# Shared rows stored straight to the output, biases picked on chip, values transposed beside attention

## The edit

It does several things. Records lose the transposed values (from five parts of 256 columns to four; the first phase stores three of them, 3 KB a row, where it stored four); TensorE transposes the values of a tile from its loaded record, at the end of the unit before the tile's, into the bank that also takes the transposed rows. The copy of x into the output is gone: the shared expert's result is added to x in `res`, with its bias, and ScalarE's queue stores each unit's rows to the output; attention alone is then written into `res` and added a sequence at a time, as before, but issued ahead of that unit's weight splits. The first-layer biases of all experts are loaded once, and VectorE picks those of each unit into `b1u`. The loads of a tile are issued ahead of the turned rows and the high halves of the gelu, instead of behind them.

```diff
-R_KV, R_Q, R_V, R_P, REC = 0, 2 * D, 3 * D, 4 * D, 5 * D
+R_KV, R_Q, R_P, REC = 0, 2 * D, 3 * D, 4 * D
...
                     sp.dma_start(b1f[:, :], b1[0]).then_inc(small_in, 16)
+                    sp.dma_start(b1e[:, :, :], b1[1:NE + 1].rearrange("e p k -> p e k")).then_inc(small_in, 16)
                     sp.dma_start(b2f[:, :], b2[0:1, :].broadcast_to([P, D])).then_inc(small_in, 16)
...
                 sp.wait_ge(q_copied, KD * (j + 1))
-                sp.wait_ge(vT_copied, KD * (j + 1))
...
-                sp.wait_ge(gelu_done, KF * done)
-                sp.dma_start(b1f[:, :], b1[e]).then_inc(b1_in, 16)
...
-            pool.dma_start(out[:, :], x[:, :]).then_inc(out_cleared, 16)
...
                 if tile_of(i) is not None:
                     attention(tile_of(i))
+                b, c = divmod(i - A0 - 1, NC)
+                if c == 0 and 1 <= b <= B:
+                    add_sequence(b - 1)
...
                 if i == NS + 1:
-                    pool.wait_ge(out_cleared, 16)
-                b, c = divmod(i - A0 - 1, NC)
-                if c == 0 and 1 <= b <= B:
-                    add_sequence(b - 1)
+                    pool.wait_ge(own_stored, 16 * NS)
...
-                for a in range(KD):
-                    act.wait_ge(vT_ps, KD * j + a + 1)
-                    act.activation(recs[p][:, :, R_V + a * P:R_V + (a + 1) * P],
-                                   (ps_y, ps_s)[a][:, :].rearrange("p (c t) -> p c t", c=NC), ACT.Copy)\
-                        .then_inc(vT_copied, 1)
...
-                                   ACT.Gelu_apprx_tanh, bias=b1f[:, j:j + 1]).then_inc(gelu_done, 1)
+                                   ACT.Gelu_apprx_tanh, bias=b1f[:, j:j + 1] if i < NS else b1u[:, i - NS, j:j + 1])\
+                        .then_inc(gelu_done, 1)
...
-                act.activation(v_hi[:, :, :], rec[p][:, R_V:R_P].rearrange("p (a t) -> p a t", a=2), ACT.Copy)\
+                act.wait_ge(vT_ps, t + 1)
+                act.activation(v_hi[:, :, :], ps_x[:, 0:D].rearrange("p (a t) -> p a t", a=2), ACT.Copy)\
...
                 gelu(i)
+                if 2 <= i <= NS + 1:
+                    act.wait_ge(o_add, i - 1)
+                    act.dma_start(out_tiles[:, 2 * i - 4:2 * i - 2, :], res[:, 2 * i - 4:2 * i - 2, :])\
+                        .then_inc(own_stored, 16)
+                if tile_of(i + 1) is not None:
+                    load_tile(tile_of(i + 1))
                 if i + 1 < NU:
                     turned(i + 1)
                 gelu_high(i)
-                if tile_of(i + 1) is not None:
-                    load_tile(tile_of(i + 1))
...
-                pe.wait_ge(kv_copied, NC * (j + 1))
-                for a, bank in enumerate((ps_y, ps_s)):
-                    pe.wait_ge(q_copied, KD * j + a + 1)
-                    for c in range(NC):
-                        last = pe.transpose(bank[:, c * P:(c + 1) * P], recs[p][:, c, D + a * P:D + (a + 1) * P], ident)
-                    last.then_inc(vT_ps, 1)
...
                 wait(pe, xT_lo_ready, i)
+                if tile_of(i - 1) is not None:
+                    pe.wait_ge(qv_lo_ready, 3 * (tile_of(i - 1) + 1))
...
-                        if need is not None and (q, jj) == (0, 0):
-                            pe.wait_ge(b1_in, need)
...
+            def turn_values(t):
+                pe.wait_ge(rec_in[t % 2], 16 * (t // 2 + 1))
+                pe.wait_ge(xT_lo_ready, A0 + t + 1)
+                for a in range(2):
+                    last = pe.transpose(ps_x[:, a * P:(a + 1) * P], rec[t % 2][:, D + a * P:D + (a + 1) * P], ident)
+                last.then_inc(vT_ps, 1)
...
                 if t is not None:
                     outcome(t)
+                if tile_of(i + 1) is not None:
+                    turn_values(tile_of(i + 1))
...
                 if n == 0:
-                    dve.wait_ge(small_in, 64)
+                    dve.wait_ge(small_in, 80)
...
+            def biases():
+                each = r_te.unsqueeze(2).broadcast_to([P, NR, KF])
+                for e in range(NE):
+                    own = b1e[:, e:e + 1, :].broadcast_to([P, NR, KF])
+                    to = b1t if e else b1u
+                    then(dve.scalar_tensor_tensor(to[:, :, :], each, float(e + 1), own, ALU.is_equal, ALU.mult))
+                    if e:
+                        last = dve.tensor_tensor(b1u[:, :, :], b1u[:, :, :], b1t[:, :, :], ALU.add)
+                        if e < NE - 1:
+                            then(last)
+                last.then_inc(b1u_ready, 1)
...
                     own = res[:, 2 * i:2 * i + 2, :]
-                    dve.tensor_tensor(own, out2, bias, ALU.add).then_inc(o_add, 1)
+                    dve.tensor_tensor(own, own, bias, ALU.add).then_inc(own_biased, 1)
+                    dve.wait_ge(own_biased, i + 1)
+                    dve.wait_ge(o_ps, 4 * (i + 1))
+                    dve.tensor_tensor(own, own, out2, ALU.add).then_inc(o_add, 1)
...
                 dve.wait_ge(out_ps, t + 1)
-                dve.wait_ge(o_add, t // 2 + 1)
-                dve.tensor_tensor(res[:, t, :], res[:, t, :], ps_y[:, D:2 * D], ALU.add).then_inc(res_done, 1)
+                if t == 0:
+                    dve.wait_ge(own_stored, 16 * NS)
+                dve.tensor_copy(res[:, t, :], ps_y[:, D:2 * D]).then_inc(res_done, 1)
...
                 if i == 4:
                     place()
+                    dve.wait_ge(small_in, 80)
+                    biases()
```

More of the change, by code:

```diff
@@ L127, in layer_kernel @@
         b1f = sb("b1f", [P, KF])
+        b1e = sb("b1e", [P, NE, KF])
+        b1u = sb("b1u", [P, NR, KF])
+        b1t = sb("b1t", [P, NR, KF])
         b2f = sb("b2f", [P, D])
@@ L132, in layer_kernel @@
         rev = late[:, C_REV - C_TRI:C_REV - C_TRI + NE]
-        unit_no = late[0:1, C_TILE - C_TRI:C_TILE - C_TRI + NR]
+        unit_no = late[:, C_TILE - C_TRI:C_TILE - C_TRI + NR]
         rows_bc = sb("rows_bc", [P, R_ALL])
@@ L160, in layer_kernel @@
         wo_hi, wo_lo = (sb(n, [P, KD, D], F32R) for n in ("wo_hi", "wo_lo"))
-        recs = [mem[:, p * NC * 4 * D:(p + 1) * NC * 4 * D].rearrange("p (c w) -> p c w", c=NC) for p in range(2)]
+        recs = [mem[:, p * NC * REC:(p + 1) * NC * REC].rearrange("p (c w) -> p c w", c=NC)[:, :, 0:R_P] for p in range(2)]
         xn = [g_sb[:, 4 * p:4 * p + 4, :] for p in range(2)]
@@ L202, in layer_kernel @@
         xn_stored, rec_stored = sems("xn_stored0", "xn_stored1"), sems("rec_stored0", "rec_stored1")
-        kv_ps, kv_copied, lg_done, q_ps, q_copied, vT_ps, vT_copied = sems(
-            "kv_ps", "kv_copied", "lg_done", "q_ps", "q_copied", "vT_ps", "vT_copied")
+        kv_ps, kv_copied, lg_done, q_ps, q_copied, vT_ps = sems(
+            "kv_ps", "kv_copied", "lg_done", "q_ps", "q_copied", "vT_ps")
         sq_ready, ksum_done, n2_done = sems("sq_ready", "ksum_done", "n2_done")
-        pad_stored, out_cleared = sems("pad_stored", "out_cleared")
+        pad_stored, own_stored = sems("pad_stored", "own_stored")
         n2_ready, nrm_ready, z_ready, gates_ready, rho_ready, key_step, route = sems(
@@ L219, in layer_kernel @@
         d_cast, d_split = sems("d_cast", "d_split")
-        w_cast, w_split, b1_in, b2_in = sems("w_cast", "w_split", "b1_in", "b2_in")
+        w_cast, w_split, b1u_ready, b2_in = sems("w_cast", "w_split", "b1u_ready", "b2_in")
         w_in = [sem(f"w_in{q}") for q in range(PIECES)]
@@ L227, in layer_kernel @@
             "g_hi_ready", "g_lo_ready", "o_ps", "o_add", "y_ready", "added")
+        own_biased = sem("own_biased")
         rec_in, decays_in = sems("rec_in0", "rec_in1"), sems("decays_in0", "decays_in1")
@@ L408, in attention @@
                     wait(pool, y_ps, t)
-                    pool.tensor_tensor(qs[:, :], rec[p][:, R_Q:R_V], rec[p][:, R_P:REC], ALU.mult).then_inc(qs_ready, 1)
+                    pool.tensor_tensor(qs[:, :], rec[p][:, R_Q:R_P], rec[p][:, R_P:REC], ALU.mult).then_inc(qs_ready, 1)
                 if c < NC - 1:
@@ L589, in gelu @@
                 if i == 0:
-                    act.wait_ge(small_in, 64)
+                    act.wait_ge(small_in, 80)
                     for p in range(2):
                         act.wait_ge(xn_stored[p], 16 * (B // 2))
+                if i == NS:
+                    act.wait_ge(b1u_ready, 1)
                 for j in range(KF):
@@ L609, in features @@
                 wait(act, A_ps, t)
-                q2 = rec[p][:, R_Q:R_V].rearrange("p (a t) -> p a t", a=2)
+                q2 = rec[p][:, R_Q:R_P].rearrange("p (a t) -> p a t", a=2)
                 for o, m in enumerate((even, odd)):
                     act.activation(q_hi[:, :, o, :], q2, ACT.Copy, scale=m).then_inc(qv_hi_ready, 1)
-                act.activation(v_hi[:, :, :], rec[p][:, R_V:R_P].rearrange("p (a t) -> p a t", a=2), ACT.Copy)\
+                act.wait_ge(vT_ps, t + 1)
+                act.activation(v_hi[:, :, :], ps_x[:, 0:D].rearrange("p (a t) -> p a t", a=2), ACT.Copy)\
```

(27 more changed lines are left out.)

## The computation

```python
xn = layernorm(x)                                       # (8, 512, 256)
# attention: 16 heads of 16
q, k, v = (heads(xn @ W.T) for W in (Wq, Wk, Wv))
k = k / max(norm(k), 1e-12);  k_bar = k.mean(-1)
rho = (1 - sigmoid(Wl * k_bar + bl)) * sigmoid(Wg * k_bar + bg)
S = rho_t * S + (1 - rho_t) * outer(v_t, k_t)           # scan over t
y_t = q_t @ S
attn = ys @ Wo.T
# feed-forward, 1024 inner columns, every expert with its own b1, b2
ffn = lambda w1, b1, w2, b2: gelu(xn @ w1.T + b1) @ w2.T + b2
comb = normalised top-2 of softmax(xn @ router_w.T + router_b)
out = x + attn + ffn(shared) + sum_e comb[:, e] * ffn(expert e)
```

## Baseline

| | |
|---|---|
| median of 3 runs | 954.57 us (951.35 to 963.25) |
| profiled execution, its span | 954.39 us, 952.1 us |
| TensorE busy | 871.4 us (92%) |
| VectorE, ScalarE, GpSimd busy | 655.3, 447.1, 559.5 us |
| moved by transfers | 205.99 MB, 216 GB/s |

### One profiled run, no edit

One profiled execution on the slowest core, in us unless ns is written; L12 is line 12 of the kernel. 1 busy time (PEld: TensorE's weight loads), 2 busy tenths in 40 slices (PEclk: granted clock), 3 DMA queues, 4 the chain that ended last, 5 costly groups with the idle time before them and its releaser, 6 DMA issues.

```text
span 952.1 us, 20984 instructions
## 1 busy us (share of the span) xinstructions
PE 871.4 (92%) x8292; PEld 840.0 (88%) x8292; DVE 655.3 (69%) x989; ACT 447.1 (47%) x879; POOL 559.5 (59%) x520
## 2 busy tenths in 40 slices
PE   2868979959999899897998999999999999999994
PEld 2867869959999899897998999999999999999994
DVE  6535377635545479787797999898988898863332
ACT  4646675534444353443443535353544444444441
POOL 5366565167764146774886867655655475643532
PEclk9989999989999999999899999999999999999998
DMA  9999987977999766888788876867868664853310
GB/s 315 129 367 353 391 311 187 281 166 123 175 170 240 277 228 226 273 285 257 248 253 264 268 239 212 296 169 237 253 150 260 213 180 110 248 166 57 51 27 0
DMA packets 92239, 205.99 MB, mean 216 GB/s; under 512 B 23840, under 2 KB 55088, under 8 KB 87984
## 3 DMA queue, kind: packets, MB, share of 16 engines
q1 hardware_dynamic: 45120, 81.00, 29.6%
q0 software_dynamic: 32304, 64.14, 28.0%
q10 hardware_dynamic: 14720, 59.52, 17.4%
HBM read 136.57 MB, written 78.26 MB: 226 GB/s over the span
## 4 chain that ended last, share of the span: by engine, by line
PE 65%; DMA 14%; POOL 8%; issue 5%; DVE 4%; ACT 2%; ACTq 0%; POOLq 0%; SPq 0%; DVEq 0%
PE ps_low L656 11%; PE ps_low L658 10%; PE ps_low L657 10%; PE ps_o L760 8%; PE ps_o L761 8%; PE ps_o L762 8%; DMA b1f<-b 6%; DMA xg<-xs 3%; DMA out<-res 3%; PE ps_y L798 2%; POOL out L430 2%; POOL xg L397 2%; PE ps_x L716 2%; DMA rec_d<-mem 1%; POOL hl L377 1%
## 5 line engine op out<-in xcount | busy, mean ns | idle before, releaser
L596 ACT ACTIVATE g_sb<-ps_low,b1f 128x256 f32<-128x256 f32 x440 | 183.5, 472 | 178.1 <-PE ps_low L658 172.8
L656 PE MATMUL ps_low<-xT_hi,wf 128*128 128x256 f32 x880 | 252.2, 287 | 14.0 <-DMA b1f<-b 8.5
L760 PE MATMUL ps_o<-wf,g_hi 128*128 128x256 f32 x880 | 253.0, 288 | 0.8 <-DVE yb L1073 0.8
L430 POOL DMA_INDIRECT out<-yb,meta_all x78 | 142.5, 1827 | 187.6 <-DVE yb L1076 109.7
L658 PE MATMUL ps_low<-xT_hi,wf 128*128 128x256 f32 x880 | 248.1, 282 | 0.0
L657 PE MATMUL ps_low<-xT_lo,wf 128*128 128x256 f32 x880 | 248.0, 282 | 0.0
L761 PE MATMUL ps_o<-wf,g_hi 128*128 128x256 f32 x880 | 247.7, 282 | 0.0
L762 PE MATMUL ps_o<-wf,g_lo 128*128 128x256 f32 x880 | 247.5, 281 | 0.0
L656 PEld LDWEIGHTS ps_low<-xT_hi,wf 128*128 128x128 f32 x880 | 168.1, 191 | 18.2 <-DMA b1f<-b 9.7
L760 PEld LDWEIGHTS ps_o<-wf,g_hi 128*128 128x128 f32 x880 | 166.5, 189 | 5.2 <-DVE yb L1073 1.0
L657 PEld LDWEIGHTS ps_low<-xT_lo,wf 128*128 128x128 f32 x880 | 168.0, 191 | 0.0
(11 more groups left out here) (180 smaller groups left out, 1370.0 us busy)
## 6 DMA issues: line engine op xcount, KB each, us to landing
wf<-wsp SPq DMA_DIRECT2D x64, 512.0 KB, 6.5
mem<-decay_d ACTq DMA_DIRECT2D x32, 1024.0 KB, 5.8
rec<-rec_d ACTq DMA_DIRECT2D x32, 640.0 KB, 8.1
wsp<-hl POOLq DMA_DIRECT2D x39, 512.0 KB, 5.0
rec_d<-mem SPq DMA_DIRECT2D x8, 2048.0 KB, 9.8
wsp<-mem SPq DMA_DIRECT2D x25, 512.0 KB, 11.8
raw<-w_all POOLq DMA_DIRECT2D x47, 256.0 KB, 6.6
mem<-w_all SPq DMA_DIRECT2D x25, 256.0 KB, 13.2
```

Source lines behind the costliest of these rows:

```text
L430: pool.indirect_dma_start(out[:, :], id_of(k, h), yb[k % 2][:, h, :], None, bounds_check=TOK - 1, oob_is_err=False, compute_op=ALU.add)\
L596: act.activation(g_sb[:, j, :], low[:, j // 2, (j % 2) * U:(j % 2 + 1) * U], ACT.Gelu_apprx_tanh, bias=b1f[:, j:j + 1]).then_inc(gelu_done, 1)
L656: pe.matmul(dst, lh, rh, start=(k == 0), stop=False)
L760: pe.matmul(dst, g_hi[p][:, j, own], wh, start=(j == 0 and m == 0), stop=False)
```

## Measured

New time over old: 1.0209, so slower.

The changed kernel took 974.18 us (median of 4 runs, 963.64 to 975.18) against 955.75 us of the kernel before in the same runs (951.35 to 963.25): 1.0209 times as long, 95% interval 1.011 to 1.0309. The forecast was 933 us, so it is wrong in its direction. The profiled execution took 973.24 us, with a span of 971.3 us; 952.1 us was the span before.

What follows compares the result with a forecast made beforehand. TensorE was taken to bound the kernel from about 215 us on. Savings of 8.5 + 9 + 6 + 9 less costs of 7, 2 and 2 gave 21.5 us saved: 933 us, 80% range 919 to 950 us.

Steps and rivals of the forecast that it cites:

- the record wait: Strongest way to slower: TensorE standing 1.5 us for the record in each of 32 tiles, 48 us, giving 981 us.
- The bias wait: TensorE's 8.5 us of waiting for the bias of a new expert would be gone, 8.5 us saved.
- The wait for qs: TensorE's 9.5 us wait where GpSimd stands behind a sequence's add; issuing the add ahead of its splits saves 6 us.
- The transposes in attention: The 64 value transposes now run where TensorE is full; 10.6 us by busy time, counted as 7 us added for overlap.
- The wait for the logits' sums: Many small packets of all biases arrive ahead of the first logits, where TensorE already waits 12.3 us; 2 us added.
- The first phase: Without value transposes and their copies, and with records a quarter smaller, eight sequences save 1.1 us each, 9 us.
- The wait for x rows: TensorE's 10.7 us wait, falling during the 41.4 us copy of x into the output; without that copy 9 us saved.
- building the biases: Picking the biases holds VectorE in the fifth unit; 2 us added.

## Afterwards

### Why the prediction was wrong

**The main cause.** The change made the bottleneck engine the first reader of a transfer that can land after the end of a unit: the record of keys, values and queries of an attention tile. TensorE now transposes a tile's values as the last item of the unit before, and there it stands 21.1 us in ten waits for the record. With the transposes moved 2.9 us down TensorE's list, to the middle of the next first layer, and nothing else altered, the kernel took 949.92 us instead of 974.18 us, and the wait for records fell to 4.0 us, that for the very first record. With the values transposed in the first phase again it took 949.47 us. Either of them takes away the whole slowdown of 18 us against the kernel before, whose median was 955.75 us beside the changed kernel and 953.48 us beside these two.

**The step that failed** is the one that set the record wait aside. The prediction named it, as the strongest way to the other side: 1.5 us in each of 32 tiles, 981 us. It gave the wait no term in the sum and the slower outcome a chance of 0.04. The mechanism was the right one, and it became 21.1 us where the sum had nothing; it struck ten tiles rather than 32, for 0.2 to 6.6 us each. Beside it stand 5.7 us of short waits ahead of the first layers of the attention stretch, of which 2.2 us are left with the transposes moved. That the 981 us came near the measured time is partly luck: 48 us of waiting were named and some 27 us came, and the rest of the way from 933 us is savings that did not come. Two things were read wrongly. The median landing time of 8.1 us was set against a unit of some 15 us, but the record is asked for only some 9 us before TensorE's unit ends (603.6 and 612.3 us in one of them), behind the decays of 1 MB. And the median hid the late ones: in the changed kernel TensorE waited for all ten records that landed 9.4 to 12.9 us after their issue, and for none of the 22 that landed within 8.5 us. In the kernel before, the records of nine of these ten tiles had taken 9.2 to 11.8 us. The kernel before had shown the same wait, on another engine:

```profile
ACT q_hi L612 <- DMA rec<-rec_d: 23.0, 11, 8.1
```

That is its ScalarE, in the view of waits: eleven waits, 23.0 us, longest 8.1 us. None of TensorE's waits in that trace is put down to it; ScalarE is busy for 447.1 of 952 us, and its first use of the record comes beside TensorE's first layer. In the changed kernel ScalarE still stands 21.4 us in ten waits, and TensorE, the engine that had no slack, now stands 21.1 us in ten of its own.

**The bias wait** (8.5 us, forecast gone): it went, but not the time. It fell in units that change the expert, and those are among the units in which the record lands latest. At 592 us in the kernel before, the bias, the decays and the record were asked for within 0.7 us, beside the next expert's weights. In the four units where TensorE stood 8.5 us for the bias it now stands 12.5 us for the record.

**The wait for qs** (9.5 us, 6 forecast back): right. It is gone, and only 0.8 to 2.3 us are left of it in the three kernels with the transposes moved or put back, in which the waits for records cannot hide it.

**The transposes in attention** (7 us forecast): right. An ordinary unit with them lasts 15.91 us, one without 15.69 us; 0.22 us times 32 is 7 us.

**The wait for the logits' sums** (2 us forecast to be added): it grew from 12.3 to 14.8 us. That is the forecast size, but the four experiments, which load the biases in the same way, show 12.5 to 17.3 us, so the agreement is partly luck, and that the small packets are the cause was not tried.

**The first phase** (9 us forecast back): too high. Three executions with the small records reach the first shared unit at 117.14, 123.19 and 122.17 us, three with the large ones at 122.85, 125.88 and 125.29 us. The means differ by 3.8 us, less than the spread of 6 us among executions of the same code. The prediction also called the transfer engines full in the stretch from 180 to 215 us; their busy share there was 0.75.

**The wait for x rows** (10.7 us, 9 forecast back): the wait went and the stretch still got longer, by 9.8 us from the first shared unit to attention in the profiled executions. New waits took its place. VectorE is held 7.6 us building the biases (2 us forecast; TensorE stands 3.1 us for them, at the place where it had stood for x rows). And the tenth and the twelfth shared unit last 15.7 and 21.5 us instead of 11.7: VectorE's wait for pieces of weights rose from 7.9 to 34.1 us, and the low halves of the rows, which stand behind the splits in its list, came late. The 4 MB of shared rows are now stored between the loads of these pieces, and the prediction counted the copy that was taken away and not the stores that came in its place. They are part of the cause at most. With the stores left out, and so x and the shared part missing from the output, VectorE's wait was 25.5 us, and 26.8 us with the values back in the first phase as well; the twelfth unit lasted 11.9 us in the one and 17.2 us in the other. The transfer engines were as full before (busy share 0.96 to 1.15 from 225 to 285 us, against 1.02 to 1.16 from 210 to 285 us after). The Trainium skill's page "DMA: Bandwidth & Descriptors", section "Issuing engines are not separate DMA queues", says that transfers run on the same 16 engines and interleave, whichever engine issues them. How much the stores delayed the loads by that is not settled here: pieces asked for between 200 and 300 us landed after 19.8 us (median) in the changed kernel and 17.1 us without the stores, but after 14.7 us with the stores and the transposes moved. What made up the rest of VectorE's wait is open. In the kernel before, TensorE's stand of 10.7 us for x rows held VectorE too (14.0 us, the longest of its waits there for the rows to turn; 6.3 us after), and pieces could land meanwhile; whether its end is what exposed the loads was not tried by itself.

**What the stores cost at the end is not settled.** Taking them out alone left 971.29 us, no measurable difference from 974.18 us; with the values back in the first phase as well it was 942.2 against 949.47 us, with overlapping intervals (all eight runs of the one at or below 945.05 us, four of ten of the other). In the profiled executions the shared stretch took 191.48 and 198.31 us without them, 208.72, 209.05 and 203.89 us with them, and 198.96 us in the kernel before. In the first pair 6.6 us of the difference were given back in attention; why that stretch was longer without them was not tried.

**The sum.** The forecast saved 21.5 us. Without the stores and with the values in the first phase, the kernel took 942.2 us, 11.3 us below the median of the kernel before and by the ratio 0.7% less, some 7 us: a third to a half of the forecast. This kernel also leaves out 4 MB of output that the changed kernel has to write. Where the rest went is not shown piece by piece; the first phase fell short, and the waits for the biases and the splits before attention remain. What taking the copy of x away gave was not measured by itself.

### What to carry to other kernels

When work moves to the engine that is full, look for what it will read and which engine has waited for that so far: a wait that is free on an engine with slack becomes the kernel's time. Put the first reader of a late transfer as far down the bottleneck's list as its own readers allow; here 2.9 us of distance were worth 24 us. Read the late landings and not only the median: 8.1 us in the middle went with 11.8 us at the longest. Traffic that is taken away in one stretch and brought back in another is to be priced in the stretch where it lands.

### What was not expected of the hardware

A standstill can cost more than itself. The twelfth shared unit of the changed kernel lasted 9.8 us longer than its neighbours, with a wait of 7.6 us in it; the granted clock of TensorE was 0.96 in the stretch of the wait and 0.81 in the next:

```profile
255.00:270.00 15.00, 8.59 (x74) 8.39 (x72) 3.04 (x7) 4.65 (x9) 11.34 (x13) 0.96 1.10 178
270.00:285.00 15.00, 13.84 (x100) 13.87 (x101) 10.33 (x14) 5.74 (x11) 7.07 (x6) 0.81 1.02 214
```

In 270 to 285 us TensorE is busy for 13.84 us and gets through 100 matmuls, where a full stretch of 15 us at clock 1.00 has 130. The Trainium skill's page "TensorE: Matmul & The Clock Gate", section "Part 1: The HAM clock gate", names 1.2 and 2.4 GHz as the two levels; a clock of 0.81 of the full one over 15 us is a mixture of both. The trace agrees: read by single microseconds the granted clock is 0.50 from 270 to 275 us and 1.00 from 276 us on. A wait did not always do this: with the values back in the first phase, one of 2.3 us made its unit 2.6 us longer, at a granted clock of 1.00 from 240 to 255 us, the stretch in which it ended.
